# A decoder layer with eight experts: the expert stage in 16 passes by group, placed inside attention's order of segments

**Profiler page.** One profiled execution on the slowest core, in us unless ns is written; L12 is line 12 of the kernel. 1 busy time (PEld: TensorE's weight loads), 2 busy tenths in 40 slices (PEclk: granted clock), 3 DMA queues, 4 the chain that ended last, 5 costly groups with the idle time before them and its releaser, 6 DMA issues.

```text
span 763.3 us, 10626 instructions
## 1 busy us (share of the span) xinstructions
PE 532.9 (70%) x4052; PEld 390.5 (51%) x4052; DVE 351.7 (46%) x948; ACT 211.1 (28%) x475; POOL 138.8 (18%) x149
## 2 busy tenths in 40 slices
PE   3226867888889989889871988730499999996000
PEld 2114654656667667666651655420277777775000
DVE  4136424656777686766862665452011111110256
ACT  1001233353445544455430544410011111110000
POOL 9200010111030120311345000005200000000770
PEclk9568788999999999999996987755599999999555
DMA  7886557644944649436471431001104444430352
GB/s 258 93 96 78 66 86 162 85 57 71 118 64 72 71 70 115 68 60 76 65 112 41 91 119 57 1 0 48 56 22 148 151 150 147 145 125 19 104 134 90
DMA packets 54054, 68.61 MB, mean 90 GB/s; under 512 B 6724, under 2 KB 47301, under 8 KB 51956
## 3 DMA queue, kind: packets, MB, share of 16 engines
q1 hardware_dynamic: 42592, 54.42, 39.6%
q0 software_dynamic: 3072, 6.83, 3.4%
q10 hardware_dynamic: 8340, 6.69, 2.8%
HBM read 32.39 MB, written 11.54 MB: 58 GB/s over the span
## 4 chain that ended last, share of the span: by engine, by line
PE 26%; issue 12%; DVE 8%; POOL 3%; another core or an unknown queue 2%; ACT 1%; DMA 1%; SPq 0%; POOLq 0%; DVEq 0%; ACTq 0%
PE work L604 6%; PE work L591 6%; POOL arena L1135 3%; PE nat L591 2%; PE nat L612 2%; PE nat L604 2%; PE byk L591 2%; DVE negm L841 2%; PE work L389 1%; PE pv L507 1%; DVE xres L1013 1%; PE nat L443 1%; PE byk L443 1%; PE pv L581 1%
## 5 line engine op out<-in xcount | busy, mean ns | idle before, releaser
L841 DVE TENSOR_REDUCE negm<-nat 128x4 f32<-128x512 f32 (+2 forms) x192 | 120.4, 641 | 115.4 <-PE nat L443 106.7
L701 ACT ACTIVATE probs<-byk 128x512 f32<-128x512 f32 (+1 forms) x192 | 106.0, 563 | 125.4 <-PE byk L443 97.0
L443 PE MATMUL byk<-arena 99*128 99x128 bf16 (+2 forms) x512 | 74.6, 249 | 0.0
L443 PE MATMUL nat<-arena 96*128 96x128 bf16 (+2 forms) x512 | 72.5, 244 | 0.0
L389 PE MATMUL work<-xT,ws 128*128 128x256 f32 x128 | 38.5, 457 | 45.3 <-DMA xT<-in_x_T 45.3
L1135 POOL DMA_INDIRECT arena<-expert_y,get x32 | 30.4, 951 | 173.4 <-DMA expert_y<-xT 164.0
L1093 POOL TENSOR_TENSOR resk<-fk,parts_k 128x512 f32<-128x512 f32 x8 | 9.3, 1159 | 270.0 <-ACT fk L645 229.4
L443 PEld LDWEIGHTS byk<-arena 99*128 99x128 bf16 x512 | 47.0, 102 | 18.7 <-issue 2.6
L443 PEld LDWEIGHTS nat<-arena 96*128 96x128 bf16 x512 | 46.3, 100 | 16.4 <-issue 2.3
L389 PEld LDWEIGHTS work<-xT,ws 128*128 128x128 f32 x128 | 28.6, 234 | 50.9 <-DMA xT<-in_x_T 37.3
L591 PE MATMUL work<-arena 128*128 128x320 f32 x144 | 44.6, 458 | 0.6 <-issue 0.6
(11 more groups left out here) (172 smaller groups left out, 875.5 us busy)
## 6 DMA issues: line engine op xcount, KB each, us to landing
arena<-parts_q SPq DMA_DIRECT2D x96, 128.0 KB, 4.3
arena<-parts_k SPq DMA_DIRECT2D x96, 128.0 KB, 5.5
arena<-in_ffn_wi SPq DMA_DIRECT2D x8, 1024.0 KB, 5.6
arena<-in_ffn_wo SPq DMA_DIRECT2D x8, 1024.0 KB, 7.5
expert_x<-zeros ACTq DMA_DIRECT2D x1, 2560.0 KB
xT<-in_x_T SPq DMA_DIRECT2D x8, 256.0 KB, 6.4
xres<-in_x ACTq DMA_DIRECT2D x1, 2048.0 KB, 13.1
cT<-in_ctx_T SPq DMA_DIRECT2D x8, 256.0 KB, 6.7
```

The lines of the kernel that those rows point to most:

```text
L443: last = nc.tensor.matmul(bank[:, i * w:(i + 1) * w], lhsT, rhs, start=False, stop=(i == heads - 1), skip_group_check=True)
L701: nc.scalar.activation(dst, src, ACT.Exp, scale=0.25).then_inc(exp_ready, 1)
L841: V.tensor_reduce(dst, src, AX, ALU.max, negate=True).then_inc(nat_free[job % 2], 1)
```

**Old kernel.**

- median of three runs: 764.24 us
- the profiled execution: its time, its span: 765.08 us, 763.3 us
- busy: PE, DVE, ACT, POOL: 532.9, 351.7, 211.1, 138.8 us
- granted TensorE clock, mean: 0.855 of 2.4 GHz
- windows: PE busy in 60 to 470 us: 331.34 of 410 us, clock 0.93
- windows: PE busy in 470 to 560 us: 43.76 of 90 us, clock 0.62
- windows: PE busy in 560 to 700 us: 139.22 of 140 us, clock 1.00
- windows: PE busy in 700 to 763.3 us: 0.13 of 63.3 us
- waits of PE in 0 to 470 us, longest group: work L389 for DMA xT<-in_x_T: 45.3 us, 4 times

**Computes.**

```python
x = _layernorm(x + self_attention(x), axis=-1)
x = _layernorm(x + cross_attention(x, ctx), axis=-1)
gate, idx = top_k(softmax(x @ w_router), 2)        # 2 groups x 1024 tokens
pos = cumsum(one_hot(idx) in order k, t) - 1       # place in (group, expert); kept if < 160
h = relu(einsum('egch,ehf->egcf', expert_in, wi))  # 8 experts, 2 groups, 160 rows
expert_out = einsum('egcf,efh->egch', h, wo)
x = _layernorm(x + sum_k gate * expert_out[its place], axis=-1)
```

**Modification.** The two groups become separate passes of 160 rows: experts 0 to 7 for group 0, then 7 to 0 for group 1, so that the last four weights of the first row of passes are used again. The passes' segments (XT transposes the tokens, H0 to H2 make the hidden features, EY the result, ES scatters it) stand in PLAN from slot 195 on, where attention's last unit has its segments at 182 to 223; they use only the three `work` banks, and four pairs of weights fit where the stacks of the last four units were. A row of `expert_x` now carries the number of its token's row, and each pass scatters its result to `token_y` by two indirect DMAs; at the end the rows lie in order and four plain loads fetch them for group 1 (those of group 0 are combined among the passes of group 1). The first three loads of x and ctx are issued at the start, partly on ScalarE's queue.

```diff
+WSLOTS = 4
+XES = 3
+PASSES = [(e, 0) for e in range(E)] + [(e, 1) for e in reversed(range(E))]
 def in_order():
-            for at, name in ((-26, "LX"), (-19, "QS"), ...
+            if b + TOK < B:
+                add(n0 + 9.6, "LX", UNIT_OF["s", b + TOK])
+            for at, name in ((-19, "QS"), ...
...
-        add(n0 + 13.2, "MT", k)
+        add(n0 + 14, "MT", k)
...
+        for i in range(TOPK * GT):
+            add(end + 3.1 + 0.75 * i, "GS", n, i)
+    begin = [195, 203, 210]
+    while len(begin) < len(PASSES) + 1:
+        begin.append(begin[-1] + 5.4)
+    for x, t in enumerate(begin):
+        if x < len(PASSES):
+            add(t, "H0", x)
+            add(t + 2, "H1", x)
+            add(t + 3.2, "H2", x)
+            add(184.5 + x if x < 2 else begin[x - 1] + 0.2, "EL", x)
+            add(begin[0] - 1 if x == 0 else begin[x - 1] + 4, "XT", x)
+        if x > 0:
+            add(t + 0.8, "EY", x - 1)
+            add(t + 1.5, "ES", x - 1)
+    for i in range(WSLOTS):
         add(first_slot(12 + i) + 30.5, "WL", i)
+        add(begin[i + 1] + 1, "WL", i + WSLOTS)
+        add(begin[E + i + 1] + 1, "WL", E + i)
+    for c in range(GB):      # FL loads rows of token_y, FC combines, FR and FF norm, FS stores
+        add(begin[E] + 4.2 + 0.1 * c, "FL", 0, c)
+        for at, name in ((0, "FC"), (1, "FR"), (2, "FF"), (2.1, "FS")):
+            add(begin[E + 1] + 2.5 * c + at, name, 0, c)
+        add(begin[-1] + 1.6 + 0.01 * c, "FL", 1, c)
+        for at, name in ((0, "FC"), (0.1, "FR"), (1.3, "FF"), (1.4, "FS")):
+            add(begin[-1] + 2 + c + at, name, 1, c)
...
         @block.sync
+            sp.dma_start(xT[:, 0, :, :], a["x_T"][0]).then_inc(x_in[0], 16)
+            def EL(x, _, layer, b):
+                e, n = PASSES[x]
+                row = (e * GROUPS + n) * CAP
+                if x % E == 0:      # all scatters of the group's tokens have landed
+                    for k in range(TOPK):
+                        for half in range(2):
+                            sp.wait_ge(put_done[k][half], GT // 2 * 16 * (n + 1))
+                if x >= XES:
+                    computed(sp, "XT", x - XES)
+                    sp.wait_ge(y_stored[(x - XES) % 2], 32 * ((x - XES) // 2 + 1))
+                sp.dma_start(xe[x % XES][:, 0, :], x_dram[row:row + P, :]).then_inc(xe_in[x % XES], 16)
+                sp.dma_start(xe[x % XES][0:REST, 1, :], x_dram[row + P:row + CAP, :]).then_inc(xe_in[x % XES], 16)
+            def FL(n, c, layer, _):
+                ...
+                sp.dma_start(got[c], y_v[:, b * QT:(b + 1) * QT, :, :]).then_inc(got_in[c], 16)
...
         @block.tensor
+            def XT(x, _, layer, b):
+                ...
+                            mm = nc.tensor.transpose(bank[:, c * CAP + t * P:c * CAP + t * P + rows_of],
+                                                     xe[x % XES][0:rows_of, t, c * P:(c + 1) * P], ident[0:rows_of, 0:rows_of])
+            def hidden(name, features):
+                def handle(x, _, layer, b):
+                    if name == "H0":
+                        pe.wait_ge(wi_in[e % WSLOTS], 16 * weight_turn(e, n))
+                        emptied(pe, "XT", x)
+                    ...
+                                mm = nc.tensor.matmul(bank[:, i * CAP:(i + 1) * CAP], wi[e % WSLOTS][:, c, f * P:(f + 1) * P],
+                                                      xeT[x % 2][:, c, :], start=(c == 0), stop=(c == C - 1))
+            def EY(x, _, layer, b):
+                ...
+                    for f in range(FC):
+                        nc.tensor.matmul(bank[:, 0:D], hT[x % 2][:, f, 0:P], wo[e % WSLOTS][:, f, :], start=(f == 0), stop=(f == FC - 1))
+                    for f in range(FC):
+                        for j in range(4):
+                            mm = nc.tensor.matmul(bank[32 * j:32 * j + REST, D:D + ZW], hT[x % 2][:, f, P:CAP],
+                                                  wo[e % WSLOTS][:, f, j * ZW:(j + 1) * ZW], start=(f == 0), stop=(f == FC - 1), ...)
         @block.scalar
+            nc.scalar.dma_start(xT[:, 1, :, :], a["x_T"][1]).then_inc(x_in[1], 16)
             nc.scalar.dma_start(ws[:, :, 2 * D:3 * D], a["w_s_v"]).then_inc(w_s_v_in, 16)
             nc.scalar.dma_start(rows[:, :, :], a["rows"].partition_broadcast(P)).then_inc(rows_in, 16)
+            nc.scalar.dma_start(xT[:, 2, :, :], a["x_T"][2]).then_inc(x_in[2], 16)
...
         @block.gpsimd
-            for tile in range(NT):
-                for k in range(TOPK):
-                    pool.indirect_dma_start(out=got[:, tile * TOPK + k, :], ..., in_=y_dram, ...)
+            def ES(x, _, layer, b):
+                emptied(pool, "EY", x)
+                pool.wait_ge(xe_in[x % XES], 32 * (x // XES + 1))
+                for t, rows_of in ((0, P), (1, REST)):
+                    pool.indirect_dma_start(out=y_dram, out_offset=bass.IndirectOffsetOnAxis(
+                        ap=xe[x % XES][0:rows_of, t, D:D + 1].bitcast(U32), axis=0), in_=ye[x % 2][0:rows_of, t, :], ...)
```

More of the change, by code:

```diff
@@ L32 @@
 GT = NT // GROUPS
-SLOTS = GROUPS * CAP
 FC = F // P
-FULL = SLOTS // P
-REST = SLOTS - FULL * P
+REST = CAP - P
+ZW = 2 * D // 8
 NG = E * TOPK * GT
+ROW = D + 4
+Y_ROWS = TOPK * NT * P
+NO_ROW = 2 * Y_ROWS
 BAD = 4096.0
@@ L69, in in_order @@
         else:
-            for at, name in ((-26, "LC"), (-19, "KC"), (-18, "CK"), (-11.5, "XC"), (-10.2, "QC"), (-9.2, "SC"), (10, "VC"),
+            if b + TOK < B:
+                add(n0 + 11.1, "LC", UNIT_OF["c", b + TOK])
+            for at, name in ((-19, "KC"), (-18, "CK"), (-11.5, "XC"), (-10.2, "QC"), (-9.2, "SC"), (10, "VC"),
                              (33.3, "FQ"), (34.4, "R1"), (35.2, "L1"), (36.4, "R2"), (37.2, "L2"), (38.5, "XR"), (40, "RT")):
@@ L88, in in_order @@
     return [seg[2:] for seg in sorted(plan)]
 PLAN = in_order()
-WORK_SEGS = ("QS", "KS", "VS", "KC", "XC", "QC", "VC", "FQ", "XR", "RT", "MT", "YA", "YB", "Y2", "WO", "GP")
+WORK_SEGS = ("QS", "KS", "VS", "KC", "XC", "QC", "VC", "FQ", "XR", "RT", "MT", "YA", "YB", "Y2", "WO", "GP", "XT", "H0", "H1", "H2", "EY")
 WB = 3
-WORK_TURN = {seg: (i % WB, i // WB) for i, seg in enumerate(seg for seg in PLAN if seg[0] in WORK_SEGS)}
-XB = 6
-PAIR_JOBS = [(kind, i, n) for i in range(2) for kind, count in (("h", FC), ("y", FULL + 1)) for n in range(count)]
@@ L101, with weights_of, weight_turn @@
[L101 to L110, removed]
+WORK_TURN = {seg[0:2]: (i % WB, i // WB) for i, seg in enumerate(seg for seg in PLAN if seg[0] in WORK_SEGS)}
+def weights_of(i):
+    e = i if i < E else 2 * WSLOTS + 3 - i
+    return e, e % WSLOTS
+def weight_turn(e, n):
+    return 1 if e < WSLOTS and n == 0 else 2 if e >= WSLOTS else 3
@@ L204, in attention_and_experts, with flat @@
         put = sb("put", [P, GROUPS * TOPK * GT], U32)
-        get = sb("get", [P, GROUPS * TOPK * GT], U32)
+        no_rows = sb("no_rows", [P, ROW // 2], U32)
         zeros = sb("zeros", [P, D // 2])
[L209 to L224, removed]
+        def flat(tile, names):
+            return tile[tuple([slice(None)] * len(tile.shape))].rearrange(f"p {names} -> p ({names})")
+        wi, wo = [], []
+        for i in range(WSLOTS):
+            at = i * PAIR_U
+            wi.append(arena[:, at:at + C * F].rearrange("p (c n) -> p c n", c=C))
+            wo.append(arena[:, at + C * F:at + PAIR_U].rearrange("p (c n) -> p c n", c=FC))
+        hT = [flat(xT, "s c t")[:, 0:FC * CAP].rearrange("p (f t) -> p f t", f=FC), flat(ws, "c n")[:, 0:FC * CAP].rearrange("p (f t) -> p f t", f=FC)]
+        xe = [flat(vone["s"], "s t h d")[:, i * 2 * ROW:(i + 1) * 2 * ROW].rearrange("p (t d) -> p t d", t=2) for i in range(XES)]
+        xeT = [flat(tile, "c t")[:, 0:C * CAP].rearrange("p (c t) -> p c t", c=C) for tile in (woT, yn_T)]
+        ye = [r["s"], ynat["s"]]
+        got = [flat(tile, names)[:, i * QT * TOPK * D:(i + 1) * QT * TOPK * D].rearrange("p (t k d) -> p t k d", t=QT, k=TOPK)
+               for tile, names in ((x1, "s t d"), (fq, "s c t")) for i in range(2)]
+        old_ctx = flat(cT, "s c t")
         last_stats = old_ctx[:, 0:NT * 6].rearrange("p (t s) -> p t s", s=6)
@@ L252, in attention_and_experts @@
         dve_seq = sem("dve_seq"); pool_seq = sem("pool_seq")
[L254 to L258, removed]
+        routed = sem("routed"); gates_ready = sem("gates_ready"); diff_ready = sem("diff_ready"); expd_ready = sem("expd_ready")
+        choice_ready = sem("choice_ready"); ids_ready = sem("ids_ready")
+        put_done = [sems(f"put_done{k}_", 2) for k in range(TOPK)]
+        wi_in = sems("wi_in", WSLOTS); wo_in = sems("wo_in", WSLOTS); xe_in = sems("xe_in", XES)
+        y_stored = sems("y_stored", 2); got_in = sems("got_in", GB)
         out_ready = sem("out_ready"); out_stored = sem("out_stored")
@@ L352, in _ @@
[L352 to L367, removed]
@@ L368, in _ @@
-            out_v = out.rearrange("b (t p) d -> p (b t) d", p=P)
[L369 to L372, removed]
```

(158 more changed lines are left out.)

178 lines of the change are left out of this document (58 added, 120 removed).

**Forecast.** From about 460 us on TensorE was taken to bound everything; 764 - 20 - 31 - 13 - 30 + 20 + 5 gave 695 us, taken as 699 us for more frictions, with a range of 675 to 728 us.

**Outcome.** Change in run time: -8.1%.

The changed kernel takes 705.28 us (median of 10 runs, 698.66 to 707.72) where the kernel before takes 767.19 us, measured beside it: 0.919 of its time, with the 95% interval [0.916, 0.923]. One of the ten runs of the kernel before took 2915.7 us, which nothing on record explains; without it their median is 767.02 us. The profiled execution took 697.92 us, with a span of 696.2 us; 67 us less than the 763.3 us of before, a little more than the medians' 62 us, since this execution is one of the fastest.

A forecast was written before the change was run, and what follows sets the result against it.

The forecast's parts named there:

- early loads: At the start, two blocks of projections waited 18.7 and 10.7 us for x; loading early saves 20 us.
- gap: Between last logits (513 us) and first expert (544.5 us), group 0's passes run while group 1 is routed and scattered: 31 us saved.
- attention's tail: In attention's last 35 us, some 13 us of TensorE's idle time get filled.
- end: After the last expert, 63 us of serial gathers and combining shrink to about 33 us: 30 us saved.
- passes: In the expert stage, 16 passes take 176 us against 156, 20 us more; waits for transposes' copy and weights add about 5.
- frictions: Over the whole kernel, the sum of 695 us was raised to 699 us for more frictions in one shared order.
- The rival: Each expert pass runs as a chain at 16 us instead of 11, adding 80 us; slower by over 1% had 0.03.

The follow-up runs named there:

- the three edits of attention alone: Kernel before with early and moved loads of x and ctx, token scatters one by one, and maxima transposes at 14 instead of 13.2 slots: 751.93 us, 0.978.

**Why the prediction came out right in sum, and where its terms were wrong.**

I predicted 699 us, in a range of 675 to 728 us, from the 764 us of three runs of the kernel before; 705.28 us were measured, beside 767.19 us before. The direction, the range and the main reason were right, but several terms were off in ways that cancelled, and that the sum came so near is partly luck. Predicted was 20 (early loads) + 31 (gap) + 13 (attention's tail) + 30 (end) - 25 (passes) = 69 us, less 4 us for frictions. Measured were 16 + 15 + 18 + 34 - 31, and 10 us in attention that the sum did not have: 62 us.

**The main cause** is that TensorE, which alone bounds the experts, no longer stands idle around routing. With the 16 passes put behind attention and behind the last scatter the kernel took 738.7 us; with them beside the scatters 723.5 us; with the first of them inside attention's tail, as in the change, 705.3 us. These 33 us are more than half of the 62 us gained. The early loads gave 16 us (alone on the kernel before: 751.4 us). The other 13 us lie between the kernel with these loads alone (751.4 us) and the one with the passes behind everything (738.7 us), and are the sum of an end 34 us shorter, passes 31 us longer and some 10 us less up to the first pass.

- *Early loads, 20 us predicted:* 16 us. The step was right: two waits for x of 18.7 and 10.7 us went, and the wait for the stacks' DMAs, which still had to land, took part of it back: TensorE stands 18.2 us for them before the first scores. Why that took some 4 us more than was counted was not separated.
- *The gap between the last logits and the first expert, 31 us predicted:* 15 us. The gap was there as predicted (28.5 us idle when the passes were put behind it), but running beside the scatters cost 12 us again, in one pass of 22.7 us instead of 10.6 us, in which TensorE paused without any wait. The trace before shows no such pause: beside the scatters of group 0 (393 to 413.5 us) TensorE was busy for 9 us only and mostly waited for VectorE, and beside those of group 1 it had next to no work. In the changed kernel two passes suffer, 17.7 and 12.1 us instead of 10.6 us. This is the term that was most mis-sized.
- *Attention's last 35 us, of whose idle time 13 us were to be filled:* 18 us (723.5 us with the passes kept out of the tail, 705.3 us with them in it). The prediction left out the clock: in this tail it was granted at 0.93 with the passes mixed in and at 0.66 without them, and attention's own matmuls run on it too. How much of the 18 us is the clock's was not measured. The tail also holds the one long wait for weights, 5.6 us up to 491.2 us, after which 12 matmuls took 3.57 instead of 1.87 us.
- *The end, 33 us predicted after 63:* 28.8 us. The mechanism was right, two scatters and plain loads instead of 32 gathers at 1.25 us each. The timeline after shows the last scatter, the first combining and the last normalizing, 3.3 us ahead of the end:

```profile
670.87 0.88 POOL L1164 DMA_INDIRECT token_y<-ynat_s,v_s  x1 [0.31 <-issue]
...
676.77 1.80 DVE L1031 SCALAR_TENSOR_TENSOR xres<-x,gates,xres 128x256 f32<-128x256 f32 x4 [7.96 <-DMA x<-token_y]
...
692.88 0.73 DVE L1047 TENSOR_SCALAR xres<-xres,cT 128x256 f32<-128x256 f32 x2
```

- *Passes, 176 us predicted, 20 more than before, and 5 us of waits:* sixteen undisturbed passes would be 169 us (16 times 10.56 us), and 10.56 us already holds the 0.57 us wait for the transposes' copy ahead of each. The narrow matmuls cost 1.1 us where up to 3.4 us were allowed. But with the passes put behind all scatters of tokens the stage took 187.2 us, 18 us above these 169 and 31 us more than before instead of 25: the price of a pass was too high and that of the waits too low. Some 13 of these 18 us lie where group 0 is combined among the passes of group 1. The timeline of the changed kernel there:

```profile
603.04 0.88 PE L598 MATMUL work<-ident,v_s 128*128 128x128 f32 x4
...
606.52 0.30 ACT L735 ACTIVATE cT<-cT,eps 128x2 f32<-128x2 f32 x1 [10.11 <-DVE cT L1038]
...
607.27 0.43 ACT L765 ACTIVATE yn_T<-work 128x320 f32<-128x320 f32 x1
...
607.80 2.47 PE L613 MATMUL work<-yn_T,arena 128*128 128x160 f32 x8 [3.88 <-ACT yn_T L765]
```

  The transposes were ready at 603.9 us. Their copy stands behind the norm's logarithm (L735) in ScalarE's order, which waited for VectorE's combining, so TensorE stood 3.9 us; and the clock then fell (0.80 in the stretch from there to 621 us): the same 12 matmuls took 3.54 instead of 1.87 us. One pass earlier it was the same, though the profile names no releaser: the copy stood behind the same two operations until 591.3 us, and TensorE stood 2.8 us. Three passes there took 15.2, 16.0 and 13.2 us instead of 10.6 us.
- *Not in the sum at all:* attention's last maxima came 26 us earlier than before, not 16. Of the two further edits in attention, the scatters taken one by one gave 3 us alone, and both together with the loads gave no more than the loads alone (751.9 us, last maxima at 453.5 us). Yet with the whole change and the passes kept behind attention and all scatters they came at 444.1 us. One difference is seen: with the three edits of attention alone TensorE paused 5.8 us beside group 0's scatters, here 0.9 us. That covers part of the 9 us; 4 us were there already at the 13th unit, ahead of any scatter (365.7 against 361.7 us), and stay open.
- *The rival, each pass a chain at 16 us, 775 us in all:* it did not happen. The three passes disturbed by the combining (15.2, 16.0 and 13.2 us) and one beside the scatters (17.7 us) are near that price; those that nothing disturbs are at 10.6 us, bound by TensorE.

**What to carry to other kernels.**

When the engine that bounds the work stands idle for a phase that others must finish first (here routing and scattering), cut the work by what the phase decides (here the group of tokens), so that the first part can run beside the rest. Here that paid 33 us, although the cut made the expert stage itself 31 us longer. Count on part of it coming back: price such an overlap from what shares the machine with it, and look for time without a named wait. In one order shared by all engines, a short copy that feeds the bounding engine must not stand behind an operation that waits for a third one.

**What the runs showed of the hardware that was not expected.**

Beside a row of GpSimd's scatters (0.98 us each, one in 1.28 us, 128 rows of about 1 KB), TensorE at times runs only about one pair of weight load and matmul in 0.3 us. The pauses between them are 0.4 to 1.1 us, with no semaphore waited for. Matmuls that otherwise follow each other in 17 ns (64 columns, four side by side) took 0.27 us each, and wider ones that follow in 141 ns took 0.30 us. With the token scatters already finished there was none of it, though weights were loaded beside the passes at up to 426 GB/s. In attention the same kind of pause cost 5.8 us in one kernel and 0.9 us in another with the same scatters, so scatters alone don't decide it; what else does is open.

The four such stretches among the passes, in three kernels, and those in attention of two further kernels (5.8 and 2.2 us of pauses) each end 0.9 to 1.4 us after the last scatter of the row has ended; for the kernel with half as many narrow instructions this is when VectorE could go on. In the attention of the other kernels single pauses of 0.3 to 2.2 us lie ahead of that end. The stretches begin well after the row's start, 12 us after it in the kernel with the passes behind attention. The clearest two: with the passes behind attention the last pause ended at 521.21 us and the last scatter at 520.05 us, in the changed kernel at 546.97 and 546.01 us.

What is slow in these stretches was not shown. For the supply of instructions speak the rate, which hardly depends on the kind of matmul, and the pauses that moved from one line to another when the instruction count changed. Against it as the whole story speaks the kernel with half as many narrow instructions: there VectorE could take a result only 8.3 us after TensorE's last record of it, 1.2 us after the last scatter. The Trainium skill, in "Runtime: NRT & Kernel Launch", "Instruction fetch mechanics", says that an engine is supplied by a DMA queue of its own in blocks of 256 instructions, and that crossing from one block to the next is mostly hidden. These traces do show such queues (the larger one with 40 packets and 0.66 MB in the whole changed kernel), but not that their blocks came late. With the passes behind attention the larger one moved a packet at 511 us and the next at 533 us, while eleven pauses lie between 510.6 and 521.2 us, so the pauses are not one for each block.
